# Sixteen-head attention: turns of sixteen equal steps that run on over the seam, and the query-side mask added by VectorE

### What does this kernel compute?

```python
# second pair (scale 1/sqrt(8), one mask for all elements and heads), third pair (biases, no mask)
h = layernorm(x)
q, k, v = heads(h @ Wq.T), heads(ctx @ Wk.T), heads(ctx @ Wv.T)      # 8 x 16 x 256 x 8
scores = einsum('bhqd,bhkd->bhqk', q, k) * scale
scores = where(mask == 0, -1e9, scores)                              # second pair alone
out = softmax(scores, -1) @ v
x = x + merge(out) @ Wo.T
```

### What was edited?

The turn has 16 steps. The units by key still run four steps behind, but the last four of an element now stand in steps 0 to 3 of the next turn. The transposes of the maxima move from step 0 to step 2, and VectorE adds them to the queries in steps 3 and 4, one half each. Both layers share one table of jobs. In the masked layer the unit by query loses its mask matmul: VectorE reads the scores from PSUM, adds a float32 mask and takes the maximum in one instruction per head, and negates all maxima once a turn.

```diff
 LAG = 4
-STEPS = UNITS + LAG
-ARRIVE = 12
...
-HEADS1 = Heads("h1", HD ** -0.5, True, False, {
-    "x": 4, "turn sums": 3, "turn normalised": 6, "project": [8, 12, 13, 16], "output": 8, "values": 17, "sums": [10, 14, 19]})
-HEADS2 = Heads("h2", 1.0, False, True, {
-    "x": 4, "turn sums": 3, "turn normalised": 6, "project": [7, 12, 14, 16], "output": 8, "values": 18, "sums": [10, 16, 17]})
+JOBS = {"maxima": 2, "x": 4, "project": [6, 7, 9, 10], "values": 11, "turn sums": 9, "turn normalised": 12, "output": 14,
+        "sums": [12, 14, 3, 6], "arrive": 12}
+HEADS1 = Heads("h1", HD ** -0.5, True, False, JOBS)
+HEADS2 = Heads("h2", 1.0, False, True, JOBS)
...
-            mask = mem.sbuf("mask", [P, 2, TB, S], BF16)
+            mask = mem.sbuf("mask", [P, TB, S], BF16)
+            mask_q = mem.sbuf("mask_q", [P, TB, S])
+            masked = mem.sbuf("masked", [P, 2, 2, S])
...
             def scores_by_query(out, j, n):
                 gp, qt, hh = unit_of(n)
-                mask_scores(out, qt, 0)
                 for g in range(2):
                     last = nc.tensor.matmul(out[:, g, :], qk[:, j, 0, gp * 2 + g, qt * P:(qt + 1) * P],
                                             k_alone[:, j, gp * 2 + g, hh, :],
-                                            start=not hw.masked, stop=not hw.masked or g == 1, skip_group_check=hw.masked)
+                                            start=True, stop=True)
...
-                for k in range(STEPS):
-                    if k == 0 and before:
+                for k in range(UNITS):
+                    if k == jobs["maxima"] and before:
                         spread_maxima()
-                    if k == 1 and last_:
-                        sums(t - 2, j, 3)
...
-                    if k in jobs["sums"] and before:
+                    if k in jobs["sums"]:
                         u = jobs["sums"].index(k)
-                        if u == 0:
-                            pe.wait_ge(v_ready, t)
-                            if last_:
-                                pe.wait_ge(on_ready, (t - 1) * 2)
-                        sums(t - 1, 1 - j, u)
-                    if now and k < UNITS:
+                        if u < 2 and before:
+                            if u == 0:
+                                pe.wait_ge(v_ready, t)
+                                if last_:
+                                    pe.wait_ge(on_ready, (t - 1) * 2)
+                            sums(t - 1, 1 - j, u)
+                        if u >= 2 and last_:
+                            sums(t - 2, j, u)
+                    if now:
...
-                    if before and k >= LAG:
-                        n = k - LAG
+                    if last_ if k < LAG else before:
+                        n = (k - LAG) % UNITS
                         if n == 0:
+                            pe.wait_ge(q_max_ready, (t - 1) * 2 + 1)
+                        if n == UNITS // 2:
                             pe.wait_ge(q_max_ready, t * 2)
-                        need(pe, p_ready, (t - 1) * UNITS + n - 1)
-                        scores_by_key(st_ps[n % 2], 1 - j, n).then_inc(st_done, 1)
+                        need(pe, p_ready, (t - 1) * UNITS + k - LAG - 1)
+                        scores_by_key(st_ps[n % 2], j if k < LAG else 1 - j, n).then_inc(st_done, 1)
...
-                if before:
-                    take_maxima()
-                for k in range(STEPS):
-                    if now and k < UNITS:
+                for k in range(UNITS):
+                    if k == jobs["maxima"] + 1 and before:
+                        take_maxima(0)
+                    if k == jobs["maxima"] + 2 and before:
+                        take_maxima(1)
+                    if now:
                         gp, qt, hh = unit_of(k)
+                        if k == 0 and before:
+                            dve.wait_ge(max_steps, t * MAX_STEPS)
                         dve.wait_ge(sn_done, t * UNITS + k + 1)
-                        nc.vector.tensor_reduce(neg_max[:, qt, gp * 2:gp * 2 + 2, hh], sn_ps[k % 2][:], AX.X, ALU.max,
-                                                negate=True).then_inc(sn_read, 1)
+                        if hw.masked:
+                            need(dve, sn_read, t * UNITS + k - 1)
+                            apart(dve)
+                            for g in range(2):
+                                last = nc.vector.tensor_tensor_reduce(
+                                    out=masked[:, k % 2, g], in0=sn_ps[k % 2][:, g, :], in1=mask_q[:, qt, :], op0=ALU.add, op1=ALU.max,
+                                    scale=1.0, scalar=-3e38, accum_out=neg_max[:, qt, gp * 2 + g, hh:hh + 1])
+                        else:
+                            last = nc.vector.tensor_reduce(neg_max[:, qt, gp * 2:gp * 2 + 2, hh], sn_ps[k % 2][:], AX.X, ALU.max,
+                                                           negate=True)
+                        last.then_inc(sn_read, 1)
```

More of the change, by code:

```diff
@@ L1285, in turns @@
                 straight(t)
+        MAX_STEPS = 5 if hw.masked else 4
         def unit_of(n):
@@ L1337, in _, with mask_scores @@
         def _(pe):
-            def mask_scores(out, tile, side_of_mask):
+            def mask_scores(out, tile):
                 if hw.masked:
-                    nc.tensor.matmul(out[:], ident_b[:], mask[:, side_of_mask, tile:tile + 1, :].to_broadcast([P, 2, S]),
+                    nc.tensor.matmul(out[:], ident_b[:], mask[:, tile:tile + 1, :].to_broadcast([P, 2, S]),
                                      start=True, stop=False, skip_group_check=True)
@@ L1357, in scores_by_key @@
                 gp, kt, hh = unit_of(n)
-                mask_scores(out, kt, 1)
+                mask_scores(out, kt)
                 for g in range(2):
@@ L1377, in spread_maxima @@
                 def spread_maxima():
-                    pe.wait_ge(max_steps, t * 4)
+                    pe.wait_ge(max_steps, t * MAX_STEPS)
                     pe.wait_ge(v_ready, t)
@@ L1382, in spread_maxima @@
                         pe.wait_ge(split_ready, t * 4 + 4)
-                    else:
-                        pe.wait_ge(x_ready, t - 2)
                     for gp in range(2):
@@ L1409, in project @@
                         pe.wait_ge(ctx_in[1 - j], ((t + 1) // 2 if isinstance(t, int) else (t - j) // 2 + j) * 16 + 16)
-                    if n == 1 and last_:
-                        pe.wait_ge(x_ready, t - 1)
-                    elif n == 1 and before:
+                    if n == 1 and before:
                         pe.wait_ge(q_max_ready, t * 2)
@@ L1441, in turn_normalised @@
                     pe.wait_ge(on_ready, (t - 1) * 2)
-                    if before:
+                    if ahead:
+                        pe.wait_ge(split_ready, (t + 1) * 4 + 4)
+                    elif before:
                         pe.wait_ge(q_max_ready, t * 2)
@@ L1519, in high_parts @@
                     last.then_inc(high_ready, 1)
-                for k in range(STEPS):
-                    if k == 2 and last_:
+                for k in range(UNITS):
+                    if k == jobs["sums"][3] + 1 and last_:
                         keep_sums(t - 2, 1)
@@ L1541, in turn @@
                                              ACT.Copy).then_inc(v_ready, 1)
[L1542 to L1545, removed]
+                    if last_ if k < LAG else before:
+                        n = (k - LAG) % UNITS
+                        act.wait_ge(st_done, (t - 1) * UNITS + k - LAG + 1)
+                        need(act, pv_done, (t - 1) * 4 + (k - LAG) // 4 - 1)
                         nc.scalar.activation(p_t[:, n % 8], st_ps[n % 2][:], ACT.Exp, scale=hw.scale).then_inc(p_ready, 1)
@@ L1559, in constants @@
                     for n in range(2):
-                        nc.vector.tensor_scalar(out=mask[:, n], in0=mask_in[:, n], scalar1=0.0, scalar2=MASKED,
+                        nc.vector.tensor_scalar(out=(mask_q, mask)[n][:], in0=mask_in[:, n], scalar1=0.0, scalar2=MASKED,
                                                 op0=ALU.is_equal, op1=ALU.mult)
@@ L1573, in turn, with take_maxima @@
             def turn(t, j, ahead, now, before, last_):
[L1574 to L1581, removed]
+                def take_maxima(gp):
+                    need(dve, st_done, (t - 2) * UNITS + gp * 8 + 8)
+                    dve.wait_ge(mt_done, (t - 1) * 2 + gp + 1)
+                    nc.vector.tensor_tensor(
+                        q_less[:, gp * 2:gp * 2 + 2, :], qk[:, 1 - j, 0, gp * 2:gp * 2 + 2, :].bitcast(F32),
+                        side[gp][:].rearrange("p (g s) -> p g s", g=2), ALU.add).then_inc(q_max_ready, 1)
                 def normalise():
@@ L1619, in maxima_as_rows @@
                     need(dve, mt_done, t * 2)
-                    m = Steps(dve, max_steps, t, 4)
+                    m = Steps(dve, max_steps, t, MAX_STEPS)
+                    if hw.masked:
```

(3 more changed lines are left out.)

### Where does the old version spend its time?

One profiled execution on the slowest core, in us unless ns is written; L12 is line 12 of the kernel. 1 busy time (PEld: TensorE's weight loads), 2 busy tenths in 40 slices (PEclk: granted clock), 3 DMA queues, 4 the chain that ended last, 5 costly groups with the idle time before them and its releaser, 6 DMA issues. The chain is left out here.

```text
span 1615.3 us, 26143 instructions
## 1 busy us (share of the span) xinstructions
PE 1103.3 (68%) x7472; PEld 889.6 (55%) x7473; DVE 870.2 (54%) x2643; ACT 619.6 (38%) x1127; POOL 567.4 (35%) x717
## 2 busy tenths in 40 slices
PE   3366419489999519858888726999999877513860
PEld 1255319367777418836566514888878765303650
DVE  2367524377666322257677477777777225431433
ACT  1211103335555302325555516777777523201320
POOL 1011142332221033342322038677776501144226
PEclk9655559699999759969999957999999988756985
DMA  7100011600000001200000020000000012001212
GB/s 237 25 20 17 5 38 55 222 11 11 7 7 1 5 26 41 60 21 11 11 6 4 1 86 1 1 1 0 0 1 1 1 48 80 5 29 46 60 54 72
DMA packets 57991, 53.64 MB, mean 33 GB/s; under 512 B 18321, under 2 KB 53681, under 8 KB 56626
## 3 DMA queue, kind: packets, MB, share of 16 engines
q1 hardware_dynamic: 52370, 29.49, 6.4%
q10 hardware_dynamic: 1440, 14.71, 2.2%
q0 software_dynamic: 4096, 8.40, 1.8%
HBM read 38.83 MB, written 13.63 MB: 32 GB/s over the span
## 5 line engine op out<-in xcount | busy, mean ns | idle before, releaser
L1806 POOL TENSOR_SCALAR pk_ones_y<-pk_iota,pk_y_t 128x128 f32<-128x128 f32 x256 | 228.1, 909 | 94.8 <-DVE pk_y_t L1975 94.8
L1546 ACT ACTIVATE h_p_t<-h_st_ps 128x512 f32<-128x512 f32 x256 | 149.8, 601 | 154.6 <-PE h_st_ps L1360 152.8
L1638 DVE TENSOR_REDUCE h_neg_max<-h_sn_ps 128x2 f32<-128x512 f32 x256 | 171.8, 687 | 51.0 <-PE h_sn_ps L1350 48.5
L1320 POOL CAST h_k_alone<-h_qk 32x512 fp32r<-32x512 f32 x128 | 77.9, 609 | 265.8 <-PE h_st_ps L1360 222.9
L1350 PE MATMUL h_sn_ps<-h_k_alone,h_qk 128*128 128x256 f32 x512 | 140.3, 363 | 20.4 <-DVE h_neg_max L1638 17.5
L1360 PE MATMUL h_st_ps<-h_q_less,h_k_alone 128*128 128x256 f32 x512 | 127.7, 335 | 4.2 <-ACT h_p_t L1546 4.2
L1350 PEld LDWEIGHTS h_sn_ps<-h_k_alone,h_qk 128*128 128x128 f32 x512 | 93.2, 200 | 41.6 <-DVE h_neg_max L1638 25.6
L1846 PEld LDWEIGHTS pk_g_ps<-pk_by_token,pk_ones_y 128*128 128x128 f32 x1024 | 115.6, 192 | 0.4
L1846 PE MATMUL pk_g_ps<-pk_by_token,pk_ones_y 128*128 128x64 f32 x1024 | 115.2, 275 | 0.0
L1836 PE MATMUL pk_d_ps<-pk_xn_t,pk_down 128*128 128x256 f32 x384 | 91.2, 395 | 14.2 <-ACT pk_acts L1874 14.2
L1360 PEld LDWEIGHTS h_st_ps<-h_q_less,h_k_alone 128*128 128x128 f32 x512 | 88.9, 192 | 19.4 <-ACT h_p_t L1546 11.4
(11 more groups left out here) (408 smaller groups left out, 2426.0 us busy)
## 6 DMA issues: line engine op xcount, KB each, us to landing
f_w<-in_f_w ACTq DMA_DIRECT2D x4, 2048.0 KB, 10.0
f_w<-in_f_w ACTq DMA_DIRECT2D x1, 4096.0 KB, 12.2
slots_x<-all_zeros SPq DMA_DIRECT2D x1, 2560.0 KB, 13.1
f3e_xs<-slots_x SPq DMA_DIRECT2D x40, 64.0 KB, 1.8
slots_y<-f3e_ys SPq DMA_DIRECT2D x40, 64.0 KB, 1.6
h_ctx_t<-in_ctx_t SPq DMA_DIRECT2D x16, 128.0 KB, 2.4
f0e_xs<-slots_x SPq DMA_DIRECT2D x24, 64.0 KB, 1.8
slots_y<-f0e_ys SPq DMA_DIRECT2D x24, 64.0 KB, 1.6
```

What stands on the lines that cost most here:

```text
L1320: last = nc.gpsimd.tensor_copy(k_alone[rows, j, gp * 2:gp * 2 + 2, hh, :], qk[rows, j, 1, gp * 2:gp * 2 + 2, :])
L1546: nc.scalar.activation(p_t[:, n % 8], st_ps[n % 2][:], ACT.Exp, scale=hw.scale).then_inc(p_ready, 1)
L1638: nc.vector.tensor_reduce(neg_max[:, qt, gp * 2:gp * 2 + 2, hh], sn_ps[k % 2][:], AX.X, ALU.max, negate=True).then_inc(sn_read, 1)
L1806: last_one = nc.gpsimd.tensor_scalar(out=ones_y[:, j, 1, group, :], in0=iota[:], scalar1=y_t[:, 1, group:group + 1], scalar2=None, op0=ALU ...
```

### What were the times without the change?

| | before |
|---|---|
| median time | 1615.65 us |
| profiled execution, its own time | 1617.33 us |
| its span | 1615.3 us |
| TensorE matmul, busy in the span | 1103.3 us (68%) |
| VectorE busy | 870.2 us (54%) |
| ScalarE busy | 619.6 us (38%) |
| GpSimd busy | 567.4 us (35%) |
| row maxima by VectorE, first to last, both layers | starts from 322.3 to 900.5 us, 256 of them |

### What did the forecast say?

TensorE was taken to pace the first layer, hand-overs the second; gains of 16 and 21 us over eight turns, 37 us cut to 33, gave 1583 us, 8 in 10 between 1560 and 1608.

### Faster or slower?

The edit cost 2.8% of the run time.

The changed kernel took 1660.95 us (median of 4 runs, 1659.13 to 1664.31), against 1616.6 us for the kernel before on the same chip (4 runs): a ratio of 1.0275, 95% interval 1.0252 to 1.0297. It is 44 us slower.

What follows compares the result with a forecast made beforehand.

Steps and rivals of the forecast that it cites:

- the granted clock: Second layer: TensorE's 22.86 us a turn holds some records at the lower clock; VectorE's 19.34 us is the floor.
- with small stalls: First layer: TensorE and VectorE both near 22.5 us give a turn of 24.5 us, some 2 us less.
- tighter chains of projection and split: Both layers: these lose some of the 37 us expected gain, leaving 33 us for the kernel.
- The fused pass on VectorE: First layer: two 128x256 add-and-maximum passes replace a 0.69 us reduction, taken as 0.9 us a unit; VectorE 22.4 us a turn.
- the strongest way to the other side: First layer: 0.65 us a pass, VectorE 28.8 us a turn, kernel about 1622 us; slower by over 0.2%: 0.10.
- The gain from the mask: First layer: dropping query units' mask matmuls saves TensorE 3.4 us a turn; the turn shortens some 2 us, 16 over eight.
- the thin tail of the second layer: Second layer: last four key units under the next element's query units fill it; turn 24.5 us, 21 us less over eight.

### Why was the prediction wrong?

**The main cause.** The prediction was 1583 us, faster by 33; measured were 1660.95 us against 1616.6, slower by 44. Two PSUM banks, called the side banks, are shared by the projections, the values, the transposes of the normalised sums and the output; a projection leaves its bank when VectorE's split, a pass of 0.87 us, has read it. In the new table of jobs TensorE reaches for each side bank two steps after it has filled it: projections in steps 9 and 10, values in step 11, transposes of the normalised sums in step 12. VectorE empties a bank only in the step between, behind that step's maxima, and in step 10 behind 1.0 us of normalising too. TensorE stood 2.36 and 0.97 us in a turn, each time until such a split was done. VectorE in turn was idle for 1.67 and 3.56 us, because the scores that it needed next were queued behind the job that waited, the second time behind 1.94 us of sums at half clock too. With those two jobs in step 13 and the output in step 15 the waits shrank to 0.24 us and the kernel took 1593.78 us, 21 us less than before the change.

**The sum for a turn of the first layer**, from 26.60 to 31.10 us. TensorE's idle time rose from 0.47 to 4.06 us (+3.6). Its work without the mask matmuls, at the full clock, is 24.21 us in the kernel that differs from the changed one only by values and transposes in step 13 and the output in step 15, against 26.13 us before (-1.9). The same work took 27.04 us after the change, because the clock fell to half (+2.8). Together +4.5 us. Each of the two layers has seven intervals between its eight turns, five of them steady; they took 24.8 us more in the first layer and 18.3 us more in the second.

**The half clock.** The prediction counted the granted clock only as something that might improve in the second layer. The trace shows it at 1.00 through the wait of 2.36 us, at a mean of 0.53 for the 7.2 us behind that wait (0.50 from 450.0 to 456.0 us) and at 1.00 again; 1.00 and 0.50 are the levels of 2.4 and 1.2 GHz. There it fell before the second wait, of 0.97 us, began; in the turn behind, with waits of 2.36 and 1.38 us, it fell only behind the second. Every steady turn of the first layer has a mean clock below 1.00 (0.84 to 0.94). With 12 repeated units of scores put into the waits, the clock stayed at 1.00 in the steady turns and the kernel took 1639.42 us, 21.5 us less, though it did more. So about half of the 44 us is the length of the waits and about half the clock that fell behind them; in the sum above, before the 1.9 us of saved work, they are 3.6 and 2.8 us. Shorter waits did not always let it fall: with the mask matmuls kept in the new order, waits of 2.08 and 1.10 us stood in a turn at 1.00, and the next turn, its first wait 2.08 us too, had 0.90. The Trainium skill, page "TensorE: Matmul & The Clock Gate", Part 1, says that "the default state is throttled, and activity releases the throttle"; the trace and the run with the repeated scores agree with it.

**The step that failed** is the sentence that both engines near 22.5 us "with small stalls" would give 24.5 us, and the one that allowed "tighter chains of projection and split" 4 us for the whole kernel. Each engine's busy time was added up, the larger was taken for the pace, and the waits between the engines were taken for small; measured were 4.06 us of idle TensorE in a turn, and 2.8 us more for the lower clock. The diff had the information: before, the projection into the values' bank stood in step 13 or 14 and the values in step 17 or 18, four steps on, and the normalised sums stood in step 6, far from any projection into their bank; after, two steps lie between both pairs, while the engines hand scores to each other in every step. Two steps were too few: the split stands behind the next maxima, and in step 10 behind the normalising too. From the start of the maxima to the end of the split VectorE worked through from 446.81 to 449.36 us, and TensorE had only one unit of scores by key to do meanwhile. With the normalising taken out of that step alone the wait was still 1.57 us.

**The fused pass on VectorE**, named as the strongest way to the other side at 0.65 us a pass, was priced too high even in the likely case. Passes start 0.35 us apart, 0.69 us a unit against the 0.9 us assumed, and VectorE was busy 19.8 us in the turn and not 22.4. It is two instructions in the trace, the pass of 0.42 us and a read of the accumulator of 0.08 us under it. The Trainium skill, page "VectorE: DVE Perf Modes", section "Two Vector instructions with no wait between them", says that an operation which also writes out its accumulator is two instructions; the trace agrees.

**The gain from the mask** was sized at 2 us a turn and was 0.9 us at best. With the mask alone moved to VectorE, in the old twenty steps, the turn fell from 26.6 to 25.7 us: TensorE's busy time fell by 2.28 us and not 3.4 (0.14 us a unit, where the prediction had 0.21), and waits for VectorE took up 1.4 us of that. The kernel took 1616.2 us, a ratio of 0.9999 (0.9986 to 1.0013). So this term would have missed even without the waits: in the kernel with the later values, transposes and output the first layer's turn is 26.0 us and not 24.5. In the new order with its waits the mask matmuls cost nothing: with them kept, the first layer's seven intervals took 201.4 us against 204.7 without, and the kernel 1652.55 us (the two were not timed side by side). With them the mean clock was 1.00 in four of the first layer's five steady turns and 0.90 in the fifth, without them 0.84 to 0.94. That they kept the clock up is argued from these traces and not shown; no run changed only that.

**What was right.** The sixteen steps do fill the thin tail of the second layer, where VectorE had stood 3.39 us with only key units left: with the values two steps later and the normalised sums and the output one step later, its turn is 24.05 us against 27.10, where the prediction had 24.5. And with the steps alone changed and the mask matmuls kept, the last interval of the first layer, where nothing is projected any more and the two waits don't arise, was shorter than before (22.5 against 23.5 us).

**What stays open.** Moving the values alone only moved the wait (3.12 us in front of the transposes, 1645.42 us), and taking the normalising out of step 10 alone shortened it little (1.57 and 1.38 us, 1649.69 us). So some 52 of the 67 us between the changed kernel and the one of 1593.78 us came only when the transposes and the output moved as well; how they share them was not taken apart further. It is open why the clock fell in some turns and not in others with waits of nearly the same length. Nor is it known why the 6 us that the mask alone gained by the end of the second layer were gone at the end of the kernel; the code behind that layer is the same, and over the eight profiles its time varied by about 6 us.

### What carries over to other kernels?

When jobs are packed into fewer steps, write down for every shared PSUM bank in which step each engine fills it, empties it and fills it again, and count a step for each thing that stands ahead of the emptying engine's turn; busy times that add up to less than the turn say nothing about such a chain. Put a job that may wait behind the work that the other engine needs next, not ahead of it. And look at the granted clock behind every wait of TensorE of a few microseconds: here the clock made the waits cost nearly twice their length (3.6 us of idle time and 2.8 us of slower work in a turn).

### What did the runs show of the hardware?

- After the change TensorE's clock fell to half within 0.6 us behind a wait of 2.36 us and was back about 7 us later, with a second wait of 0.97 us inside that time; each steady turn of the first layer had waits of 2.35 or 2.36 us and such a loss of clock (mean 0.84 to 0.94). With 2.08 and 1.10 us in the same places, and more matmuls around them, the clock of the turn stayed at 1.00.
- Adding matmuls that nobody reads into the waits made the kernel 21.5 us faster; the clock of the steady turns was 1.00 with them.
- An add and maximum in one pass on VectorE, 128x256 from PSUM and SBUF in float32, with the output written and the maximum accumulated, starts every 0.35 us; a plain maximum of 128x512 from PSUM takes 0.69 us, so that masking on the way raised VectorE's busy time by only 1.5 us in a turn of 16 units (18.59 to 20.10).
